# Gelu written back into its PSUM bank and split from there; GpSimd additions as pairs of operations

**Profile.** How to read it: one execution, slowest core, us unless ns; L and a number is a source line. 1 busy time by engine, 2 the same in 40 slices (tenths; PEclk the granted TensorE clock), 3 DMA queues, 4 the chain that set the end, 5 groups by cost and what they waited for, 6 DMA issues and landing times.

```text
span 183.8 us, 3538 instructions; the slowest of 8 cores (180.8 to 183.8 us)
## 1 busy us (share of the span) xinstructions
PE 172.0 (94%) x1308; PEld 166.2 (90%) x1308; DVE 150.4 (82%) x228; ACT 131.2 (71%) x222; POOL 105.8 (58%) x79
## 2 busy tenths in 40 slices
PE   7578999999997799999998999999999999989994
PEld 7587999899997799999997999878999999979993
DVE  1277889989999789989999999778279999689541
ACT  3069699699789368899987699174059979598830
POOL 3079997999339999059996160010049920299500
PEclk9969999999999699999999999999699999999999
DMA  5898999999544984573745666130007761300011
GB/s 116 235 306 219 356 324 290 323 380 292 164 121 94 262 271 131 153 200 111 219 133 185 164 204 182 68 119 0 0 0 203 211 203 76 113 1 4 0 57 57
DMA packets 9793, 30.09 MB, mean 164 GB/s; under 512 B 1632, under 2 KB 2544, under 8 KB 9776
## 3 DMA queue, kind: packets, MB, share of 16 engines
q1 hardware_dynamic: 9776, 29.86, 54.0%
HBM read 29.27 MB, written 0.52 MB: 162 GB/s over the span
## 4 chain that ended last, share of the span: by engine, by line
PE 36%; POOL 27%; issue 20%; DVE 13%; ACT 1%; POOLq 0%; DVEq 0%; ACTq 0%
PE ACC L978 12%; PE G L950 7%; POOL XT L375 7%; PE CONV L993 6%; PE CONV L950 5%; DVE W1l L681 4%; POOL P L441 3%; POOL RS L365 3%; POOL Xl L400 3%; POOL Xh L394 3%; DVE Hl L685 3%; POOL XN L390 2%; POOL W1C L410 2%; PE STAT L978 2%; POOL W2l L426 1%
## 5 line engine op out<-in xcount | busy, mean ns | idle before, releaser
L685 DVE TENSOR_TENSOR Hl<-HR,Hh 128x512 fp32r<-128x512 f32 x48 | 40.1, 839 | 4.5 <-ACT Hh L511 4.5
L365 POOL TENSOR_TENSOR RS<-VE,half 128x1 f32<-128x1 f32 (+1 forms) x8 | 8.6, 1077 | 55.9 <-DVE VE L625 55.9
L375 POOL TENSOR_SCALAR XT<-XT,BT 128x256 f32<-128x256 f32 x20 | 35.0, 1760 | 0.0
L681 DVE TENSOR_TENSOR W1l<-RAWW,W1h 128x1024 fp32r<-128x1024 f32 x23 | 33.0, 1439 | 2.3 <-ACT W1h L463 2.0
L681 DVE TENSOR_TENSOR W2l<-RAWW,W2h 128x1024 fp32r<-128x1024 f32 x23 | 29.1, 1267 | 3.1 <-ACT W2h L463 3.1
L978 PE MATMUL ACC<-Hl,W2h 128*128 128x256 f32 x184 | 31.0, 287 | 0.5 <-DVE Hl L685 0.4
L511 ACT ACTIVATE Hh<-HR 128x512 fp32r<-128x512 f32 x48 | 30.2, 629 | 1.5 <-PE STAT L978 0.6
L978 PE MATMUL ACC<-Hh,W2h 128*128 128x256 f32 x184 | 30.5, 285 | 0.3 <-DVE W2l L681 0.3
L978 PE MATMUL ACC<-Hh,W2l 128*128 128x256 f32 x184 | 30.4, 284 | 0.0
L978 PEld LDWEIGHTS ACC<-Hl,W2h 128*128 128x128 f32 x184 | 25.8, 191 | 1.2 <-DVE Hl L685 1.1
L978 PEld LDWEIGHTS ACC<-Hh,W2h 128*128 128x128 f32 x184 | 25.8, 191 | 0.5 <-DVE W2l L681 0.5
(11 more groups left out here) (97 smaller groups left out, 306.7 us busy)
## 6 DMA issues: line engine op xcount, KB each, us to landing
RAWW<-w SPq DMA_DIRECT2D x47, 512.0 KB, 4.6
XT<-x SPq DMA_DIRECT2D x3, 512.0 KB, 11.7
P<-cw_band SPq DMA_DIRECT2D x3, 512.0 KB, 10.5
XT<-x SPq DMA_DIRECT2D x2, 256.0 KB, 3.2
RAWW<-w SPq DMA_DIRECT2D x2, 256.0 KB, 7.0
XT<-cw_edge SPq DMA_DIRECT2D x1, 288.0 KB, 4.0
out<-XT SPq DMA_DIRECT2D x1, 256.0 KB, 2.0
out<-XT SPq DMA_DIRECT2D x2, 128.0 KB, 1.8
```

Source lines behind the costliest of these rows:

```text
L365: nc.gpsimd.tensor_tensor(RS[:, s], VE[:, s], half[:, s], ALU.pow).then_inc(rs_done, 1)
L375: nc.gpsimd.tensor_scalar(at, at, BT2[:, E, c:c + 1], None, ALU.add).then_inc(biased, 1)
L681: nc.vector.tensor_tensor(dst, src, high.bitcast(F32), ALU.subtract).then_inc(wlo, 1)
L685: nc.vector.tensor_tensor(Hl[:, u % RING], HR[:, u % 2], Hh[:, u % RING].bitcast(F32), ALU.subtract).then_inc(hlo, 1)
```

**Timings so far.**

| what | value |
|---|---|
| time, median of 3 (lowest to highest) | 184.99 us (184.61 to 185.68) |
| span of the profiled execution, slowest core | 183.8 us |
| spans of the other cores | 180.8 to 183.1 us |
| TensorE busy | 172.0 us (94%) |
| VectorE busy | 150.4 us (82%) |
| ScalarE busy | 131.2 us (71%) |
| GpSimd busy | 105.8 us (58%) |
| ScalarE waiting for `Hl` before a gelu | 5.7 us, 9 times |
| `HR` to `Hh` copy on ScalarE, 128x512 | 48 of 629 ns |
| gelu into `HR`, 128x256 | 72 of 469 to 472 ns, 24 of 552 to 556 ns |

**Computes.**

```python
def mlp(x, w1, b1, w2, b2):                       # layers 0, 2, 3; layer 3 uses the exact gelu
    h = gelu(einsum('bend,edh->benh', x, w1) + b1)   # D = 256, H = 1024
    return einsum('benh,ehd->bend', h, w2) + b2

x = x + mlp(group_norm(x), L0 ...)
x = x + conv3x3(pad_edge(group_norm(x)), binarize(weight)) + bias
x = x + mlp(group_norm(x), L2 ...)
x = x + mlp(group_norm(x), L3 ...)
```

**Change tried.** The gelu writes over the PSUM bank that it reads. The copy to `Hh` and the subtraction for `Hl` read that bank, and `HR` is gone with ScalarE's wait for it. `g1` waits for `Hl` of the unit four before it, where it waited for the gelu. GpSimd's bias additions are written as add and multiply by 1.0, and its one weight copy as two multiplications by 1.0.

```diff
-        HR = sb("HR", [PART, 2, BANK])
...
# GpSimd
-                    nc.gpsimd.tensor_scalar(at, at, BT2[:, E, c:c + 1], None, ALU.add).then_inc(biased, 1)
+                    nc.gpsimd.tensor_scalar(at, at, BT2[:, E, c:c + 1], 1.0, ALU.add, ALU.mult).then_inc(biased, 1)
...
-                        nc.gpsimd.tensor_copy(high, raw).then_inc(whi_pool, 1)
+                        nc.gpsimd.tensor_scalar(high, raw, 1.0, 1.0, ALU.mult, ALU.mult).then_inc(whi_pool, 1)
...
-                nc.gpsimd.tensor_scalar(at, at, BT2P[:, blk:blk + 1], None, ALU.add).then_inc(biased, 1)
+                nc.gpsimd.tensor_scalar(at, at, BT2P[:, blk:blk + 1], 1.0, ALU.add, ALU.mult).then_inc(biased, 1)
...
# ScalarE, gelu(u)
                 act.wait_ge(g1_done, u + 1)
-                wait(act, hlo, u - 1)
...
-                    nc.scalar.activation(HR[:, u % 2, own], FIRST[u % BANKS][:, own], f, bias=bias[:, t:t + 1],
-                                         scale=scale).then_inc(gelu_done, 1)
+                    at = FIRST[u % BANKS][:, own]
+                    nc.scalar.activation(at, at, f, bias=bias[:, t:t + 1], scale=scale).then_inc(gelu_done, 1)
...
-                nc.scalar.activation(Hh[:, u % RING], HR[:, u % 2], ACT.Copy).then_inc(hhi, 1)
+                nc.scalar.activation(Hh[:, u % RING], FIRST[u % BANKS][:], ACT.Copy).then_inc(hhi, 1)
...
# VectorE, h_lo(u)
-                nc.vector.tensor_tensor(Hl[:, u % RING], HR[:, u % 2], Hh[:, u % RING].bitcast(F32), ALU.subtract
-                                        ).then_inc(hlo, 1)
+                nc.vector.tensor_tensor(Hl[:, u % RING], FIRST[u % BANKS][:], Hh[:, u % RING].bitcast(F32),
+                                        ALU.subtract).then_inc(hlo, 1)
...
# TensorE, g1(u)
-                wait(pe, gelu_done, TPU * (u - BANKS + 1))
+                wait(pe, hlo, u - BANKS + 1)
...
# TensorE, before the convolution
-            pe.wait_ge(gelu_done, TPU * UPE * C)
+            pe.wait_ge(hlo, UPE * C)
```

**Predicted.** TensorE was taken to bound the kernel through most of layer 0, except where VectorE and GpSimd come late. Gains of 1.9, 1.4, 0.7 and 1.0 us made 5.0 us at most; about 3.7 us taken, giving 181.3 us (178.8 to 184.3).

**Outcome.** The kernel now needs 2.6% less time.

| kernel | median us (lowest to highest) | ratio to before (95% interval) |
|---|---|---|
| before, runs beside the changed kernel | 184.80 (183.60 to 185.68) | |
| changed | 179.69 (179.15 to 180.00) | 0.9738 (0.9690 to 0.9786) |

The change makes the kernel faster by 5.1 us. The profiled execution has a span of 177.7 us on its slowest core (core 6), where it was 183.8 us (core 2).

What follows compares the result with a forecast made beforehand.

Steps and rivals of the forecast that it cites:

- TensorE was held up where VectorE and GpSimd came late together: Layer 0: TensorE busy only 4.11 us between 56 and 62 us, waiting for input that GpSimd normalizes and splits.
- `Hl` from 839 ns to about 690 ns, some 7 us of VectorE: VectorE's `Hl` with an input in PSUM: mean falls by that much, the 7 us being over 48 units.
- the two hold each other up: VectorE and GpSimd: `Hl` takes 674 up to 1777 ns, a GpSimd normalization of one shape 0.77 or 2.25 us.
- The pairs: 400 to 500 ns for an addition, 10 us or more of GpSimd, mostly off the path: GpSimd's 24 bias additions as two operations: 400 to 500 ns each undisturbed, from at least 917 ns, saving 10 us or more.
- The new wait of `g1` costs nothing: TensorE's `g1`: no cost, as `g2` of the unit four before, already issued, waited for the same `Hl`.
- 5.0 us at most: Most gain on TensorE's path: 1.9 us near 60 us, 1.4 us clock, 0.7 us near 105 us, 1.0 us at 165 us.
- The two waits near 60 us: TensorE near 60 us, waiting for GpSimd's normalized and split input: 1.9 us of idle time counted as gain.
- The wait of 1.0 us for the weight split near 165 us: TensorE at 165 us, waiting for a weight split: 1.0 us of idle time counted as gain.
- The waits on statistics were to stay: TensorE's waits on statistics stay, like weight loads and the chain through the convolution; no size given.
- the 0.7 us "near 105 us": TensorE from 100 to 110 us loses 0.70 us while VectorE is busy for 9.87 us; counted as gain.
- The lowered clock of 1.4 us: TensorE's granted clock of 0.83 over the 8 us after 62 us: 8 x 0.17 = 1.4 us counted as gain.
- The strongest way to the other side: PSUM copy and subtraction some 100 ns slower; layer 3's first units and late weight splits lose 1.5 us net: 186.5 us; slower: 0.07.

Runs made afterwards that it cites:

- the PSUM part of the change alone: Changed kernel with GpSimd's bias additions and weight copy put back as single operations: 179.00 us, ratio 0.9734 to the kernel before.
- the pairs alone: Kernel before with only GpSimd's bias additions and weight copy written as two operations each: 183.49 us, ratio 0.9942.

**Why the prediction was right.**

The main cause, shown from both sides: the subtraction that makes `Hl` no longer has both inputs in SBUF, so it and GpSimd no longer hold each other up. With only that input moved to PSUM in the kernel before (and TensorE's wait for `Hl` that this needs), the kernel took 179.63 us against 184.47 us (ratio 0.9746, 0.9673 to 0.9820). With `Hl` made from two SBUF inputs again in the changed kernel, it took 183.66 us (0.9969, 0.9929 to 1.0009). The whole change measured 0.9738.

- **TensorE was held up where VectorE and GpSimd came late together.** The forecast said so, and it holds on all eight cores. Between 56 and 62 us TensorE was busy for 4.08 to 4.20 us before and for 6.00 us after. GpSimd's sequence from reciprocal root to `Xl`, which it waited for, took 7.6 us and takes 4.1 us, and VectorE releases it 2.8 us sooner.
- **`Hl` from 839 ns to about 690 ns, some 7 us of VectorE.** Measured: 681 ns for one pair of banks and 686 ns for the other. By the groups' busy time, 40.1 us became 32.8 us. The least duration stayed where it was, so PSUM is not faster to read here; only the time spent held up is gone. The Trainium skill, "SBUF — State Buffer", section "Who interferes with whom", says that a VectorE instruction with two SBUF inputs contends with a GpSimd instruction that reads SBUF, and that one with at most one SBUF input, outside the modes that use both of VectorE's ports, does not. The runs agree: 1,777 and 2,279 ns at most with two inputs, 694 ns with one. In the trace before, every `Hl` of 0.86 us or more ran beside an instruction of GpSimd, and those with none beside them took 0.68 to 0.69 us.
- **Both sides of the contention pay.** With the PSUM part of the change alone, the pairs left out, GpSimd's busy time fell from 105.8 to 93.1 us, though its instructions were those of before. The forecast said that the two hold each other up, but gave GpSimd's share of this no figure.
- **The pairs: 400 to 500 ns for an addition, 10 us or more of GpSimd, mostly off the path.** The addition measured 467 ns at its least. With the pairs alone the 24 additions fell from 43.2 us (35.0 + 8.2) to 33.3 us (25.5 + 7.8), so by the 10 us that were forecast, and the kernel gained 0.58% (ratio 0.9942, 0.9898 to 0.9986). In the changed kernel they are down to 23.3 us (19.0 + 4.3); the rest of that is contention, for with the PSUM part alone they took 35.7 us (28.0 + 7.7). On top of the PSUM part nothing can be seen of the pairs: 0.9734 without them, 0.9738 with them, at intervals of 0.8% and 0.5% to either side.
- **The new wait of `g1` costs nothing.** Agreed: in the changed kernel no matmul of `g1` waits for `Hl` on any core.
- **The size was off: "5.0 us at most", of which 3.7 us were taken.** Measured: 5.1 us, which puts the time of 179.69 us near the fast end of the range (178.8 us). Nearly nothing had to be taken off, and the count was short in layer 0. The starts of TensorE's matmuls show it: from the first `g1` to the convolution the eight cores took 100.0 to 103.4 us before (median 101.2) and 95.9 to 97.9 us after (median 96.4), so 4.8 us less. Without the lowered clock the forecast had 2.6 us there. It left out the idle time from 16 to 56 us: 1.2 us on the slowest core before and none after, 0.5 to 1.7 us over the eight cores before and 0.0 to 1.4 us after. And idle time understates a stop, as the modelled end of the last matmul reaches into it. The two waits near 60 us show 0.97 and 0.92 us of idle time, but the groups of four matmuls behind them start 1.62 and 1.56 us after the ones ahead, where undisturbed groups follow each other every 0.47 to 0.48 us. So 2.2 us were lost there and not 1.9 us. The wait of 1.0 us for the weight split near 165 us is gone on all cores; the stretch from the start of layer 3 to the last matmul became 0.7 us shorter (median 26.3 to 25.6 us), as small waits come in its place.
- **The waits on statistics were to stay.** They did not. Before, TensorE waited for VectorE's `MV` on every core, 0.7 to 2.3 us in all; after, 0.3 to 0.7 us on three cores and not at all on five. The forecast was at odds with itself here: the 0.7 us "near 105 us" that it counted as won was such a wait, of 0.70 us, and it ended at 100.80 us.
- **The lowered clock of 1.4 us held for fewer cores than it seemed.** From 62 to 70 us the granted clock was 0.83 and 0.81 on two of the eight cores before, one of them the slowest, and 1.00 on the other six, which had been idle just as long. After the change it is 1.00 on all eight. With the pairs alone, where the idle time stayed, it was 0.92 and 0.86 on two cores. Such means stand for a stretch partly at 1.2 GHz and otherwise at 2.4 GHz. In this stretch the drop came only where TensorE had been idle from 56 to 62 us, and there on few cores; what sets it off on one core and not on another was not found. The forecast had no term for the clock behind the convolution. From 120 to 130 us it was 0.66 on the slowest core of the changed kernel, 0.83 on three cores and 1.00 on four; layer 2, from its first `g1` to the start of layer 3, took 26.4 us on the slowest core and 24.1 to 25.8 us on the others. Over the whole span the mean granted clock of the slowest core went from 0.972 to 0.962. So the slowest core won nothing by the clock as a whole; its gain is that of the waits.
- **The strongest way to the other side did not come.** The forecast's way to a slower kernel (186.5 us) had the copy and the subtraction 100 ns slower from PSUM. The copy took 596 to 597 ns where it took 629 ns, the gelu 444 ns where it took 469 to 472 ns, and the subtraction stayed at its least duration. The Trainium skill, "ScalarE: Activation LUTs", section "Step-by-step: what each stage is for", says that writing to PSUM is faster for ScalarE than writing to SBUF; the gelu agrees, by 25 to 28 ns for 256 elements. What ScalarE gains was not needed for the result: the kernel that moved only the input of `Hl` has neither the shorter operations nor the removed wait.

What stays open: the changed kernel with `Hl` from two SBUF inputs was no faster than the kernel before with the pairs alone (183.66 against 183.49 us), so nothing of ScalarE's gain or of its removed wait shows there. No run put that wait back by itself. Nor was it measured which of the GpSimd instructions cost most when they met `Hl`.

**What to carry to other kernels.**

Look for VectorE instructions with a least duration far below their greatest, and ask whether both inputs lie in SBUF while GpSimd is busy: moving one input to PSUM frees both engines, and here one moved operand was worth 2.5% of the time. Count the gain where the bounding engine waits, for all its idle stretches and not the largest alone. Shortening the other engine's work is worth little where it was idle before the sequence that others wait for: the pairs alone took 9.1 us off GpSimd's busy time and 1.0 us off the kernel's time. And compare an instruction's duration between two kernels only where nothing else holds it up, or over all cores.

**What the runs showed of the hardware.**

GpSimd's `tensor_scalar` with one operation took 911 to 917 ns at its least on the eight cores for 128x256 float32 elements, and 465 to 468 ns with two operations (add, then multiply by 1.0). The form with two operations was the shorter one, by about half.

The weight copy of 128x1024 elements to float32r shows no such difference. On the slowest cores it took 2,032 ns as a copy before and 1,044 ns as two multiplications by 1.0 after, but that is contention. On other cores of the changed kernel the two multiplications took up to 2,022 ns, and in the two kernels that kept the copy and read `Hl`'s first input from PSUM, the copy took 1,029 to 1,047 ns on four of the sixteen cores.

The contention is not gone: the splits for `W1l` on VectorE, both inputs in SBUF, still go from 1,210 to 2,419 ns, and their mean of 1,450 ns is that of before (1,439 ns). GpSimd's subtraction for `Xl` even takes longer than before, 1,944 ns in the mean where it took 1,676 ns.
